# The first feed-forward product interleaved with the last output tiles of attention

### Which function is being tuned?

```python
h = layernorm(x) * (1 + ca) + sa
q, k, v = h @ Wq + bq, h @ Wk + bk, h @ Wv + bv      # 8 heads
attn = softmax(q @ k.T / sqrt(128))
ao = attn @ v1 - lam * (attn @ v2)
x1 = x + ga * ((1 - 0.8) * (layernorm(ao) * ln_w + ln_b) @ Wo + bo)
h2 = layernorm(x1) * (1 + cb) + sb
out = x1 + gb * (gelu(h2 @ w1 + b1) @ w2 + b2)
```

### Which lines change?

The first product of block 0 becomes a generator, `up`, that yields after each matmul. The tail calls it between the slots of its last eight tiles, 14 matmuls in each; the tiles use five PSUM banks in turn and the first product three. 24 more matmuls go ahead of `o_rest`, the other 56 of the first 24 groups behind it. GELU's results lie at RV instead of RW, and the two halves of w2 change to RW and SL: the second half (loads 4 to 7) is loaded in the tail, the first behind `o_rest`. The second product begins with w2's second half. The two reciprocal square roots of a tile in the tail go from ScalarE (Ln, Exp) to GpSimd (an addition, a power). In `o_rest`, the evictions of the transposes alternate between VectorE and ScalarE instead of ScalarE alone.

```diff
@@ -941,7 +941,7 @@
 
     V2, S2 = ("vector", "vector"), ("scalar", "scalar")
     IN_ATT = ("gpsimd", ("gpsimd", "gpsimd"), "vector", V2, V2)
-    TAIL = ("scalar", ("gpsimd", "gpsimd"), "scalar", ("vector", "scalar"), S2)
+    TAIL = ("gpsimd", ("gpsimd", "gpsimd"), "scalar", ("vector", "scalar"), S2)
     n_tile = 0
 
     def begin_tiles():
@@ -1006,15 +1006,15 @@
     for i in range(4):
         free[i] = exp_tok[NG - 2 + i // 2]
     k_att = p.last("pe")
-    w2lo = at("w2lo", 16 * H, BF16, RV)
+    w2lo = at("w2lo", 16 * H, BF16, RW)
     w2hi = at("w2hi", 16 * H, BF16, SL[0])
 
-    def load_w2(n):
+    def load_w2(n, waits):
 
         half, o = (w2lo, w2hi)[n // 4], (4 * n) % 16
         p.dma("sync", half[:, :].rearrange("p (k n) -> p k n", k=16)[:, o:o + 4, :],
               w2_scr[:, :].rearrange("(k p) n -> p k n", p=128)[:, 4 * n:4 * n + 4, :],
-              "w2%d" % (n // 2), [k_att, p.last("wc2")])
+              "w2%d" % (n // 2), waits + [p.last("wc2")])
 
     h2F = [at("h2F%d" % i, KT * CW, BF16, o) for i, o in enumerate((EX, SL[2] + 8192))]
     k_h2F = {}
@@ -1023,12 +1023,40 @@
         k_h2F[b] = p.dma("sync", h2F[b % 2][:, :], h2T_scr[b, :, :],
                          "hf%d" % (b % 2), [h2T_tok[2 * b], h2T_tok[2 * b + 1]] + waits)
 
-    banks = itertools.cycle((7, 0, 1, 2, 3, 4, 5, 6))
+    g_sb = [at("g%d" % i, CW, BF16, RV + 1024 * i) for i in range(MT)]
+    UB = (0, 1, 2)
+    gelu_tok, nu = {}, [0]
+
+    def up(b, mts):
+
+        for mt in mts:
+            ub = UB[nu[0] % 3]
+            nu[0] += 1
+            for kt in range(KT):
+                k = mm(bank(ub), w1q[mt // 8][:, kt * 1024 + mt % 8 * 128:][:, 0:128],
+                       h2F[b % 2][:, kt * CW:(kt + 1) * CW], kt == 0, kt == KT - 1,
+                       [free[ub], k_h2F[b], p.last("w1%d" % (mt // 8))] if kt == 0 else (),
+                       sig=kt == KT - 1)
+                if kt == KT - 1:
+                    gelu_tok[mt] = free[ub] = act(g_sb[mt][:, :], bank(ub), AF.Gelu, [k, k_att],
+                                                  bias=vecT[:, C_B1 + mt:C_B1 + mt + 1])
+                yield
+
+    def all_of(gen):
+        for _ in gen:
+            pass
+
+
+    banks = itertools.cycle((7, 3, 4, 5, 6))
+    load_h2(0, [k_att, ao_tok[NG // NT - 1], ao_tok[NG // NT - 2]])
+    up0 = up(0, range(24))
     for t in range(n_tile, NT):
-        for _ in o_tile(t, banks, TAIL):
-            pass
-        if t == n_tile:
-            load_h2(0, [k_att, ao_tok[NG // NT - 1], ao_tok[NG // NT - 2]])
+        for i, _ in enumerate(o_tile(t, banks, TAIL)):
+            if t > n_tile + 1:
+                for _ in range(2 if i % 4 < 3 else 1):
+                    next(up0, None)
+        if n_tile + 3 <= t < n_tile + 7:
+            load_w2(t - n_tile + 1, [k_att])
     o_store_x1(NT - 1)
     o_norm2(NT - 2, "vector")
     o_stats_x1(NT - 1, "gpsimd")
@@ -1037,21 +1065,17 @@
     def o_rest():
         rest = iter((7, 3, 4, 5))
         for t in range(NT, NT + 4):
-            o_late(t, TAIL, rest)
-
-
-    g_sb = [at("g%d" % i, CW, BF16, RW + 1024 * i) for i in range(MT)]
+            o_late(t, TAIL[:4] + (("vector", "scalar"),), rest)
+
+
     x1f = [at("x1f%d" % i, H, F32, o) for i, o in enumerate(
         (SL[2], SL[2] + 4096, STG + 8192, STG + 12288))]
     gb_b = at("gb_b", H, F32, STG)
     gbb2 = at("gbb2", H, F32, STG + 4096)
     yt = [at("yt%d" % i, 512, F32, EX + 8192 + 2048 * i) for i in range(2)]
-    UB = (0, 1, 2)
     YB = (3, 4, 5, 6)
     f_tok, out_tok, y_pe, xb_tok = {}, {}, {}, {}
     yt_tok = [None, None]
-    nu = 0
-    gelu_tok = {}
 
     def load_x1(t):
         s = t % 4
@@ -1061,36 +1085,24 @@
         xb_tok[t] = tt(x1f[s][:, :], x1f[s][:, :], gbb2[:, :], ALU.add, [kx, k_gbb2],
                        eng="gpsimd")
 
+    for _ in range(24):
+        next(up0, None)
+    o_rest()
+    o_end = [p.last("pe"), p.last("dve"), p.last("pl"), p.last("act")]
+    o_st = [st_tok[t] for t in range(NT - 5, NT)]
+    for n in range(6, 8):
+        load_w1(n, o_end + o_st)
+    for n in range(4):
+        load_w2(n, o_end + o_st)
+    k_w2 = [p.last("w2%d" % q) for q in range(4)]
+    k_gb = p.dma("sync", gb_b[:, :], g_scr[1, :].partition_broadcast(128), "ga",
+                 o_end + [g_tok[6], g_tok[7]])
+    k_b2 = p.dma("sync", gbb2[:, :], b2_d[:].partition_broadcast(128), "bo", o_end)
+    k_gbb2 = tt(gbb2[:, :], gbb2[:, :], gb_b[:, :], ALU.mult, [k_gb, k_b2], eng="gpsimd")
+    all_of(up0)
     for b in range(NC):
-        for mt in range(MT):
-            if b == 0 and mt == 4:
-                o_rest()
-                o_end = [p.last("pe"), p.last("dve"), p.last("pl"), p.last("act")]
-                o_st = [st_tok[t] for t in range(NT - 5, NT)]
-                for n in range(6, 8):
-                    load_w1(n, o_end + o_st)
-                for n in range(8):
-                    load_w2(n)
-                k_w1 = [p.last("w1%d" % q) for q in range(4)]
-                k_w2 = [p.last("w2%d" % q) for q in range(4)]
-                k_gb = p.dma("sync", gb_b[:, :], g_scr[1, :].partition_broadcast(128), "ga",
-                             o_end + [g_tok[6], g_tok[7]])
-                k_b2 = p.dma("sync", gbb2[:, :], b2_d[:].partition_broadcast(128), "bo", o_end)
-                k_gbb2 = tt(gbb2[:, :], gbb2[:, :], gb_b[:, :], ALU.mult, [k_gb, k_b2],
-                            eng="gpsimd")
-            ub = UB[nu % 3]
-            nu += 1
-            for kt in range(KT):
-                k = mm(bank(ub), w1q[mt // 8][:, kt * 1024 + mt % 8 * 128:][:, 0:128],
-                       h2F[b % 2][:, kt * CW:(kt + 1) * CW], kt == 0, kt == KT - 1,
-                       [free[ub], k_h2F[b], p.last("w1%d" % (mt // 8))] if kt == 0 else (),
-                       sig=kt == KT - 1)
-            w = [k]
-            if b == 0 and mt == 16:
-                w += o_end + o_st
-            gelu_tok[mt] = free[ub] = act(g_sb[mt][:, :], bank(ub), AF.Gelu, w,
-                                          bias=vecT[:, C_B1 + mt:C_B1 + mt + 1])
-        u_pe = k
+        all_of(up(b, range(24 if b == 0 else 0, MT)))
+        u_pe = p.last("pe")
         if b == 0:
             load_h2(1, [h2T_tok[NT // 2 - 1], h2T_tok[NT // 2 - 2]])
         for i in range(4):
@@ -1103,11 +1115,13 @@
             for ch in range(2):
                 yb = YB[(2 * t + ch) % 4]
                 cs = slice(ch * 512, (ch + 1) * 512)
-                for kt in range(MT):
+                for n in range(MT):
+                    kt = (n + 16) % MT
                     k = mm(bank(yb), g_sb[kt][:, i * 128:(i + 1) * 128],
-                           (w2lo, w2hi)[kt // 16][:, kt % 16 * H + ch * 512:kt % 16 * H + (ch + 1) * 512], kt == 0, kt == MT - 1,
-                           ([free[yb]] if kt == 0 else []) + [gelu_tok[kt], k_w2[kt // 8]],
-                           sig=kt == MT - 1)
+                           (w2lo, w2hi)[kt // 16][:, kt % 16 * H + ch * 512:][:, 0:512],
+                           n == 0, n == MT - 1,
+                           ([free[yb]] if n == 0 else []) + [gelu_tok[kt], k_w2[kt // 8]],
+                           sig=n == MT - 1)
                 free[yb] = tt(yt[ch][:, :], bank(yb), gb_b[:, cs], ALU.mult, [k, k_gb])
                 f_tok[(t, ch)] = tt(x1f[t % 4][:, cs], x1f[t % 4][:, cs], yt[ch][:, :], ALU.add,
                                     [free[yb], xb_tok[t]])
```

### What did one profiled run look like?

The page is one execution under the profiler, slowest core; times in us unless marked ns, Lnnn a source line. Parts: engine busy times, 40 slices in busy tenths (PEclk is TensorE's granted clock), DMA queues, the critical chain, the costliest instruction groups (busy, mean ns, idle before and its releaser), DMA issues.

```text
span 2463.9 us, 44292 instructions; the slowest of 8 cores (2436.9 to 2463.9 us)
## 1 busy us (share of the span) xinstructions
PE 2345.8 (95%) x17764; PEld 1327.1 (54%) x17764; DVE 583.3 (24%) x1114; ACT 1417.2 (58%) x1521; POOL 451.7 (18%) x423
## 2 busy tenths in 40 slices
PE   2899999999999899999999998899999999999999
PEld 1444666666666566666666665444444444444444
DVE  2632111111111211111236667411102020101101
ACT  1732999999889799999877776612130302112130
POOL 1320011111111111111045556411001010101000
PEclk9887899999999999999999999999999999999999
DMA  9704011031231312113255456661111020111101
GB/s 185 251 5 66 5 27 27 6 53 36 48 53 31 52 31 44 35 31 63 51 150 163 141 165 185 200 211 54 43 43 54 33 86 18 69 35 52 52 18 43
DMA packets 108023, 179.58 MB, mean 73 GB/s; under 512 B 37984, under 2 KB 70828, under 8 KB 106288
## 3 DMA queue, kind: packets, MB, share of 16 engines
q1 hardware_dynamic: 88976, 140.57, 18.6%
q0 software_dynamic: 18704, 35.65, 9.4%
q10 hardware_dynamic: 144, 0.52, 0.1%
HBM read 162.04 MB, written 67.12 MB: 93 GB/s over the span
## 4 chain that ended last, share of the span: by engine, by line
PE 89%; DVE 3%; issue 3%; DMA 2%; ACT 2%; POOL 0%; DVEq 0%; SPq 0%; ACTq 0%; POOLq 0%
PE bk L195 45%; PE sc L195 43%; DMA wm<-wmod 2%; PE bk L199 1%; DVE ao_ch L206 1%; DVE rec L624 1%; ACT h2T L202 1%; ACT hT L202 1%; PE sc L199 0%; DVE bst L787 0%; DMA xr<-x 0%; DMA xo<-x 0%; DVE Wo_sb L214 0%; DVE bst L301 0%; DVE bst L303 0%
## 5 line engine op out<-in xcount | busy, mean ns | idle before, releaser
L202 ACT ACTIVATE expT<-sc,Bneg 128x1024 bf16<-128x1024 f32 x1024 | 1111.0, 1116 | 181.5 <-PE sc L195 175.4
L195 PEld LDWEIGHTS bk<-v_aug,expT 128*128 128x128 bf16 x8192 | 547.7, 98 | 240.5 <-issue 37.6
L195 PE MATMUL bk<-v_aug,expT 128*128 128x129 bf16 x8192 | 645.4, 222 | 14.5 <-DVE rec L624 8.4
L195 PE MATMUL sc<-qS,kS 128*128 128x512 bf16 x2048 | 615.2, 382 | 1.2 <-DVE v_aug L206 0.4
L202 ACT ACTIVATE g<-sc,vecT 128x512 bf16<-128x512 f32 x256 | 175.5, 688 | 646.6 <-PE sc L195 646.6
L195 PE MATMUL sc<-h2F,w1q 128*128 128x512 bf16 x2048 | 443.8, 379 | 3.5 <-ACT g L202 3.5
L195 PEld LDWEIGHTS sc<-h2F,w1q 128*128 128x128 bf16 x2048 | 200.2, 98 | 245.1 <-issue 4.4
L195 PE MATMUL bk<-hT,Wre 128*128 128x512 bf16 x768 | 266.3, 383 | 3.8 <-DVE tg L218 2.8
L206 POOL TENSOR_TENSOR x1f<-x1f,gbb 128x1024 f32<-128x1024 f32 x32 | 75.5, 2363 | 715.3 <-DMA x1f<-x_scr 715.3
L195 PE MATMUL bk<-w2hi,g 128*128 128x512 bf16 x768 | 173.6, 379 | 0.0
L195 PE MATMUL bk<-w2lo,g 128*128 128x512 bf16 x768 | 173.6, 379 | 0.0
(11 more groups left out here) (140 smaller groups left out, 1481.4 us busy)
## 6 DMA issues: line engine op xcount, KB each, us to landing
xr<-x SPq DMA_DIRECT2D x32, 512.0 KB, 7.0
w_scr<-w POOLq DMA_DIRECT2D x32, 512.0 KB, 5.4
xo<-x SPq DMA_DIRECT2D x32, 512.0 KB, 5.5
x_scr<-xo SPq DMA_DIRECT2D x32, 512.0 KB, 4.2
x1f<-x_scr SPq DMA_DIRECT2D x32, 512.0 KB, 4.1
out<-x1f SPq DMA_DIRECT2D x32, 512.0 KB, 2.9
wms<-wmod POOLq DMA_DIRECT2D x8, 1024.0 KB, 9.1
ao_scr<-ao_ch SPq DMA_DIRECT2D x32, 256.0 KB, 2.7
```

The lines of the kernel that those rows point to most:

```text
L195: return p.op("tensor", lambda e: e.matmul(out, lhsT, rhs, start=start, stop=stop, skip_group_check=True), waits, sig)
L202: return p.op("scalar", lambda e: e.activation(out, in_, fn, bias=bias, scale=scale), waits, sig)
```

### How long did it take before?

| | us |
|---|---|
| median of 3 timed runs | 2446.02 |
| the profiled execution, time | 2465.43 |
| the profiled execution, span of the slowest core (5) | 2463.9 |
| TensorE busy in the span | 2345.8 (95%) |
| ScalarE busy | 1417.2 (58%) |
| VectorE busy | 583.3 (24%) |
| GpSimd busy | 451.7 (18%) |
| spans of the eight cores | 2436.9 to 2463.9 |

### What was predicted before the run?

TensorE was taken to end the chain without being full, coupled in order with a nearly full GpSimd. Tail 2 x 6.1 + 8 x 8.2 = 78 us against 85, plus about 2 us from GELU waits: 2436 us, range 2428 to 2447.

### Faster or slower?

The edit hardly moved the run time (-0.26%).

The time is 2439.8 us (median of 20 runs) against 2446.69 us before (20 runs on the same chips): ratio 0.9974, 95% interval 0.9967 to 0.9982. The change gained 6.4 to 6.9 us. On the chip of four of the experiments some executions of every kernel, the one before among them, took about 20 us longer, lost before attention ends on two or four cores at a clock of 0.98, so the experiments are compared by a stretch of the trace and not by the total.

What follows compares the result with a forecast made beforehand.

Steps and rivals of the forecast that it cites:

- TensorE's gaps in the tail: Last ten tiles after attention: some 16 us of TensorE time lost, mostly waiting for ScalarE's aoT copies; ceiling about 20 us.
- the first two tiles: First two of the last ten tiles after attention, put at 6.1 us each.
- The forecast of 10 us gained: From attention's end through the last transposes: 7.5 us gained in the tail, about 2 us more from GELU waits.
- The filled tile: Each of the tail's last eight tiles: 7.5 us of TensorE work, put at 8.2 us with GpSimd nearly full too.
- The smaller number of PSUM banks: In the tail's tiles: only five PSUM banks, one reason for putting a filled tile at 8.2 us; no separate size.
- The step that failed: Behind the tail: the early half of w2 and the other order of the second product should cost nothing.
- The GELU waits behind the last transposes: Behind the last transposes' evictions: 3.5 us lost to GELU before, about 2 us of gain expected.
- The way to end slower: Filled tiles: GpSimd's in-order queue stretches each to 9.8 us, time 2450 us; chance of ending slower 0.01.

### Why was the prediction right in its total, and where it was not?

**The main cause.** The gain comes from filling TensorE's gaps in the tail, and more than half of what that brings is paid back. With nothing interleaved and all else as in the changed kernel, the stretch from the end of attention to the first product with w2 takes 135.7 us; with the interleaving it takes 114.3 us. So interleaving is worth 21.4 us. The move of the statistics (two reciprocal square roots per tile) from ScalarE to GpSimd, made alone in the kernel before, lengthens the stretch from 122.1 to 132.8 us, by 10.7 us. The rest of the change costs some 2.9 us (135.7 less 132.8), which is about what the first two tiles lose (18.3 us against 15.5 us), where a 1 MB load now goes ahead of their reloads. The sum is 21.4 - 10.7 - 2.9 = 7.8 us, against 6.9 us between the medians (2446.69 to 2439.8). These shares add up by construction, since each is the difference of two kernels in a row, and they hold for this order of steps only: the statistics moved alone gave 132.8 us, the interleaving with the statistics left on ScalarE 141.1 us, both together 114.3 us against 122.1 us before. Neither half gains without the other.

**The forecast of 10 us gained was right in direction and mechanism.** It said that TensorE's gaps in the tail, the ten tiles behind attention, would take up part of the 112 matmuls moved there: the tail would grow by some 17 us for 24.6 us of matmuls. It grew by 15.3 us (61.0 to 76.3) for 24.2 us. What it did not see is that interleaving does more than fill gaps: with the statistics on GpSimd, a tile behind the first two took 6.7 us without the fourteen matmuls (3.0 us) and 7.2 us with them.

**The filled tile was mis-sized.** It was put at 8.2 us, because GpSimd, with the statistics, and TensorE would both be nearly full and coupled in order. It measured 7.37 us, which is TensorE's own work without a wait: 8 x 0.83 = 6.6 us better than forecast. GpSimd is 86% busy in these tiles (6.36 us of 7.37, the mean over five of them), and this costs nothing: with fourteen independent matmuls per tile in front of it, TensorE asks for each copy later than it is made. The smaller number of PSUM banks for the tiles, five and not eight, was named as a reason too, and without interleaving no cost of it shows (6.7 us per tile with five, 6.9 us with eight).

**The first two tiles were mis-sized the other way.** They were put at 6.1 us each, the mean of the ten tiles before, 12.2 us. But from the end of attention to the third tile's product it took 14.9 us before already (median of the cores), and 18.9 us after. Nothing is interleaved in these two, so every wait in them shows. The change issues the 1 MB load of the first h2 block ahead of the first reloads of the attention result, and the wait for these went from a median of 2.8 us to 7.6 us, with half clock for five us behind it. With this load put back alone, the wait was 2.1 us (median of the cores) and the first two tiles took 15.5 us, but the stretch became only 1.3 us shorter, within the spread of the cores, since a wait of up to 4.9 us for ScalarE's copy, with half clock behind it, took its place. That copy stood behind a normalization that waited for the statistics. The two mistakes, 6.6 us one way and 6.7 us the other, nearly cancel, and that is luck: the tail was forecast at 78 us and took 76.3 us.

**The step that failed: what comes behind the tail was said to cost nothing.** The prediction looked at the early half of w2 and the order of the second product, and no wait for w2 shows in the trace after. It did not look at the last quarter of w1. Its load waits for the end of the last transposes, as before; but 160 matmuls of the first product (35 us) stood between these and the first use then, and now, with more of the product moved ahead, 56 (12 us). On seven of eight cores TensorE waited 1.1 to 4.7 us for it, and on the slowest core it ran at half clock behind (granted clock 0.50 from 1588 to 1590 us). With that load issued as soon as its own buffer is free the stretch was 109.9 us, 4.4 us shorter, and the time 2434.4 us. The GELU waits behind the last transposes, forecast at 2 us gained, were 3.5 us before on the core of the profile; they are gone on all cores, and 0.45 us of waiting for VectorE stands there now. The split of the transposes' evictions over two engines is not shown to be the cause: with the split but without interleaving, VectorE's normalized tiles came 3.3 to 4.5 us late at this place.

**The way to end slower, a filled tile of 9.8 us by GpSimd's queue and a time of 2450 us, did not come, but its cost is real where nothing is interleaved.** With the statistics on GpSimd and no interleaving two tiles took 14.7 to 15.3 us, against 12.1 to 13.1 us before. GpSimd's power, the last step of the reciprocal square root, comes late, VectorE waits for it, ScalarE waits for VectorE, and the copy for TensorE is queued behind. Interleaving hides this latency: a filled tile shows no wait.

**Moving the statistics is the price of interleaving GELU.** With the statistics back on ScalarE and the first product still in the slots, the stretch was 141.1 us and the time 2465.8 us, 26 us more than with them on GpSimd: ScalarE loaded tables 23 times in some eight tiles, 1.28 us each, as it went from GELU to Ln and Exp, which compute the statistics there, and back.

### What carries over to other kernels?

Work put into the gaps of an in-order engine paid twice here, by the gaps and by hiding latency that other engines may then take on; so a move that slows a stage by itself can be right together with the filling, and neither half should be judged alone. Before interleaving a function on ScalarE, see which functions it will alternate with. When work is pulled forward, list every load whose transfer time it used to cover, and every load that now stands ahead of an urgent one in the same queue.

### What did the runs show of the hardware that was not expected?

- With the statistics back on ScalarE, a table load ran back to back with the instructions around it: 1.28 us between Exp and GELU, with 0.01 to 0.15 us on either side.
- After one wait of 7.7 us the granted clock was 0.50 from 1499 to 1504 us, and eight matmuls of 128x512 took 3.57 us after a wait of 4.99 us in the run without interleaving (granted clock 0.50 from 1541.5 to 1545 us), where later, at full clock, the timeline gives 1.73 us from one eight to the next (1577.36 to 1579.09 us). Through the filled tiles of the changed kernel the clock was 0.99.
- With the 1 MB load back behind the reloads, these landed in 3.3 and 3.8 us after issue and not in 8.1 and 8.3 us. TensorE's wait for them fell from 7.6 to 2.1 us (medians of the cores), but the stretch only by 1.3 us, less than the cores differ: on seven of eight cores ScalarE's next copy was 2.0 to 4.9 us late as well, hidden until then.
